# Encoder chunks of a two-way LSTM written out, and side work moved between its half steps

**Trace summary.** How to read it: one execution, slowest core, us unless ns; L and a number is a source line. 1 busy time by engine, 2 the same in 40 slices (tenths; PEclk the granted TensorE clock), 3 DMA queues, 4 the chain that set the end, 5 groups by cost and what they waited for, 6 DMA issues and landing times.

```text
span 711.5 us, 29259 instructions
## 1 busy us (share of the span) xinstructions
PE 554.8 (78%) x10362; PEld 459.8 (65%) x10362; DVE 505.7 (71%) x3823; ACT 308.6 (43%) x1942; POOL 79.3 (11%) x275
## 2 busy tenths in 40 slices
PE   6998999878888888888886577777777777777774
PEld 5766878767777777777765455555555555555553
DVE  5787898997777877777776556555655555555667
ACT  3676554555555555555553233333333333333331
POOL 7674011000000000000000010011011011011000
PEclk9997555555555555555555555555555555555555
DMA  8990000000000000000000000000000000000000
GB/s 334 393 398 14 3 4 2 4 3 4 2 1 0 0 0 0 0 0 0 0 2 2 2 1 1 0 0 0 0 0 0 0 0 0 0 0 0 1 1 24
DMA packets 5844, 21.34 MB, mean 30 GB/s; under 512 B 2641, under 2 KB 2771, under 8 KB 3734
## 3 DMA queue, kind: packets, MB, share of 16 engines
q1 hardware_dynamic: 4214, 19.79, 7.1%
q0 software_dynamic: 768, 0.53, 0.3%
q10 hardware_dynamic: 800, 0.20, 0.1%
HBM read 19.99 MB, written 0.39 MB: 29 GB/s over the span
## 4 chain that ended last, share of the span: by engine, by line
DVE 35%; PE 33%; ACT 17%; issue 8%; POOL 5%; DMA 1%; DVEq 0%; ACTq 0%; POOLq 0%
PE zA L518 17%; ACT p_x L1114 11%; DVE prod L1496 8%; DVE G L1502 8%; DVE ha L1515 6%; ACT G L1106 6%; PE p_a L518 5%; DVE H L1516 4%; DVE hb L1521 4%; PE p_b L518 3%; PE p_x L518 3%; DVE dec_sub L1527 2%; POOL emb L407 2%; PE p_t L518 2%; PE p_small L518 2%
## 5 line engine op out<-in xcount | busy, mean ns | idle before, releaser
L1114 ACT ACTIVATE p_x<-G 128x8 f32<-128x8 f32 x576 | 104.1, 181 | 218.0 <-DVE G L1502 218.0
L1496 DVE SCALAR_TENSOR_TENSOR prod<-G 128x16 f32<-128x16 f32 x576 | 101.2, 176 | 75.1 <-ACT G L1106 72.3
L1106 ACT ACTIVATE G<-zA 128x24 f32<-128x24 f32 x384 | 73.1, 190 | 142.6 <-PE zA L518 141.9
L1515 DVE TENSOR_TENSOR ha<-osc,p_x 128x8 f16<-128x8 f32 x384 | 62.3, 162 | 50.2 <-ACT p_x L1114 48.1
L1502 DVE SCALAR_TENSOR_TENSOR G<-prod 128x8 f32<-128x8 f32 x576 | 96.0, 167 | 0.0
L518 PE MATMUL zA<-dec_sub,Ua 128*128 128x8 f16 x576 | 56.8, 175 | 47.5 <-DVE dec_sub L1527 47.2
L518 PEld LDWEIGHTS zA<-dec_sub,Ua 128*128 128x128 f16 x576 | 40.5, 104 | 75.0 <-DVE dec_sub L1527 73.8
L518 PE MATMUL zA<-ha,Ua 128*128 128x8 f16 x573 | 56.6, 175 | 24.9 <-DVE ha L1515 22.9
L518 PE MATMUL p_a<-ha,Ua 128*128 128x8 f16 x573 | 56.4, 174 | 22.8 <-DVE ha L1515 21.6
L518 PE MATMUL zA<-zcs,ident 128*128 128x24 f16 x384 | 44.3, 192 | 37.6 <-ACT G L1106 36.6
L1527 DVE TENSOR_TENSOR dec_sub<-osc,p_x 128x8 f16<-128x8 f32 x192 | 32.5, 169 | 47.3 <-ACT p_x L1114 47.3
(11 more groups left out here) (311 smaller groups left out, 1945.0 us busy)
## 6 DMA issues: line engine op xcount, KB each, us to landing
X<-xg SPq DMA_DIRECT2D x8, 1024.0 KB, 12.7
XT<-xt SPq DMA_DIRECT2D x8, 1024.0 KB, 14.2
ca<-packa SPq DMA_DIRECT2D x2, 512.0 KB, 15.0
ca<-packa SPq DMA_DIRECT2D x1, 768.0 KB, 15.2
ca<-packa SPq DMA_DIRECT2D x1, 264.5 KB, 3.0
emb<-table,hidx POOLq DMA_INDIRECT x16, 6.3
ca<-packa SPq DMA_DIRECT2D x1, 221.5 KB, 15.3
out<-fin SPq DMA_DIRECT2D x2, 96.0 KB, 1.9
```

What stands on the lines that cost most here:

```text
L1106: act.activation(G[d][:, par, 1:4, :], z_bank[d][:, zp * 3 * B:(zp + 1) * 3 * B].rearrange("p (g b) -> p g b", g=3), ACT.Tanh, scale=Z_ACT ...
L1114: act.activation(tc[d] if out is None else out, G[d][:, 1 - par, 0, :], ACT.Tanh, scale=0.5).then_inc(L["tanhc"][d], 1)
L1496: v.scalar_tensor_tensor(prod[d][:, :, :], G[d][:, par, 2:4, :], 1.0, G[d][:, par, 0:2, :], ALU.add, ALU.mult).then_inc(L["prod"][d], 1)
L1515: v.tensor_tensor(ha[d][:, :], osc[d][:, :], tc[d], ALU.mult).then_inc(L["ha"][d], 1)
```

**Timings so far.**

| what | value |
|---|---|
| median of 3 runs | 713.45 us |
| the profiled execution, its own time | 713.28 us |
| its span | 711.5 us |
| PE busy | 554.8 us (78%) |
| DVE busy | 505.7 us (71%) |
| ACT busy | 308.6 us (43%) |
| granted TensorE clock over the encoder (80 to 400 us) | 0.50 |
| DVE busy of 20 us, 140 to 160 us (decoder's weights beside) | 19.02 |
| DVE busy of 20 us, 300 to 320 us (no pieces beside) | 15.73 |
| one text square on ScalarE (L1096), with its accumulator read | 0.33 + 0.19 us |

**Reference program.**

```python
h = tok(x)                                    # patch attention, 64 tokens of width 64
h = concatenate([h, txt(x_txt)], axis=1)      # 192 tokens
h = h + attn(layernorm(h))
h = h + ffn(layernorm(h))                     # rank the tokens, gelu MLP on the best half

def attn(x):                                  # B = 8, T = 192, hidden 128
    h_fwd = lstm(x @ Wf + bf, Uf)             # last state of each direction
    h_bwd = lstm(x @ Wb + bb, Ub, reverse=True)
    rep = broadcast(concatenate([h_fwd, h_bwd]))
    return lstm(rep @ Wd + bd, Ud, return_sequences=True) @ Wo + bo

def step(d, c, h):                            # i, f, g, o from x @ W + b + h @ U
    c = sigmoid(f) * c + sigmoid(i) * tanh(g)
    h = sigmoid(o) * tanh(c)
```

**Patch.** The `Fori` loops of the encoder on TensorE, VectorE and ScalarE become Python loops, so that every chunk is written out; the decoder's loops stay. In the first four chunks the pieces of the late strips, of the early text and of the late image chunks are in other half steps. The squares of the late image chunks and of the early text are done on VectorE (for the image a copy from PSUM and a product, for the text a centring, a product and a sum) in place of ScalarE's Square with accumulator, and the scaling of the early text is four instructions in place of eight.

```diff
-        CENTRE_AT = {EARLY: (19, 20), EARLY + 1: (53, 54)}
-        SPREAD_AT = {EARLY: (34, 35), EARLY + 1: (67, 68)}
+        CENTRE_AT = {EARLY: (5, 6), EARLY + 1: (65, 66)}
+        SQUARE_AT = {EARLY: 8, EARLY + 1: 66}
+        VAR_AT = {EARLY: 14, EARLY + 1: 70}
+        ROOT_AT = {EARLY: 17, EARLY + 1: 70}
+        SPREAD_AT = {EARLY: (41, 42), EARLY + 1: (85, 86)}
...
-        HIGH_AT, LOW_AT = 85, 97
+        HIGH_AT, LOW_AT = 94, 106
...
# TensorE
-            PIXEL_AT = (18, 21, 22, 25, 26, 29, 30, 33)
+            LAST_PROBS_AT = (7, 8, 11, 12)
+            ATTN_AT = (10, 13, 17, 18, 21, 22)
+            PIXEL_AT = (25, 26, 29, 30, 33, 34, 37, 38)
+            LAST_ATTN_AT = (49, 50, 53, 54, 57, 58)
+            NORMAL_AT = (56, 59, 60, 63)
+            RAW_AT = (64, 67, 68, 71)
+            EARLY_RAW_AT = (80, 83, 84, 87)
...
-                elif hs in range(5, 9):
-                    last_probs_out(hs - 5)
-                elif hs in range(12, 18):
-                    late_attn_out(AHEAD, hs - 12, p_x1)
+                elif hs in LAST_PROBS_AT:
+                    last_probs_out(LAST_PROBS_AT.index(hs))
+                elif hs in ATTN_AT:
+                    late_attn_out(AHEAD, ATTN_AT.index(hs), p_x1)
...
-                elif hs in range(39, 43):
-                    late_sums_out(STRIPS - 1, hs - 39)
-                elif hs in (43, 44):
-                    late_attn_out(STRIPS - 1, hs - 43, p_b)
-                elif hs in range(47, 51):
-                    late_attn_out(STRIPS - 1, hs - 45, p_b)
-                elif hs in range(58, 62):
-                    k = 61 - hs
+                elif hs in range(44, 48):
+                    late_sums_out(STRIPS - 1, hs - 44)
+                elif hs in LAST_ATTN_AT:
+                    late_attn_out(STRIPS - 1, LAST_ATTN_AT.index(hs), p_b)
+                elif hs in NORMAL_AT:
+                    k = 3 - NORMAL_AT.index(hs)
...
-            with pe.Fori(BESIDE_CHUNKS, CHUNKS - 1) as c:
+            for c in range(BESIDE_CHUNKS, CHUNKS - 1):
                 enc_body(c, True)
...
# ScalarE
-            SQUARED_AT = (18, 19, 21, 22)
-
-            def beside(hs):
-
-                if hs in SQUARED_AT:
-                    k = SQUARED_AT.index(hs)
-                    if k == 0:
-                        act.wait_ge(S["tmean"], 2)
-                    act.activation(txt_sq[:, k, :], txt[:, k, :], ACT.Square, bias=tmean[:, k:k + 1],
-                                   accum_out=tssq[:, k:k + 1]).then_inc(S["esq"], 1)
-                for c in LATE:
-                    q = c - EARLY
-                    if hs == CENTRE_AT[c][1] + (0 if q == 0 else 1):
-                        act.wait_ge(S["cen"], 2 + q)
-                        act.activation(sqT[:, c * CC:c * CC + CC], p_t[0:D, 0:CC], ACT.Square).then_inc(S["sq"], 1)
...
             for c in range(BESIDE_CHUNKS):
-                enc_body(c, beside)
-            with act.Fori(BESIDE_CHUNKS, CHUNKS) as c:
+                enc_body(c)
+            for c in range(BESIDE_CHUNKS, CHUNKS):
                 enc_body(c)
...
# VectorE
+            def early_centred(k):
+                if k == 0:
+                    v.wait_ge(S["tmean"], 2)
+                v.tensor_scalar(txtn[:, k, :], txt[:, k, :], tmean[:, k:k + 1], None, ALU.add).then_inc(S["ecen"], 1)
+
+            def early_squares(j):
+                v.wait_ge(S["ecen"], 2 * j + 2)
+                c = slice(2 * j, 2 * j + 2)
+                v.tensor_tensor(txt_sq[:, c, :], txtn[:, c, :], txtn[:, c, :], ALU.mult).then_inc(S["esq"], 1)
+
+            def early_sums(j):
+                v.wait_ge(S["esq"], j + 1)
+                text_squares(2 * j, 2 * j + 2).then_inc(S["esums"], 1)
+
+            def early_scaled(k):
+                if k == 0:
+                    v.wait_ge(S["enewton"], 12)
+                ins = v.tensor_scalar(txt2[:, k, :, :], txtn[:, k:k + 1, :].broadcast_to([128, 2, D]), troot[:, k:k + 1],
+                                      None, ALU.mult)
+                if k == 3:
+                    ins.then_inc(S["txtn"], 1)
...
-            SCALED_AT = (41, 46, 47, 48, 49, 52, 53, 54)
-            COPIED_AT = (67, 68, 73, 74)
-            TEXT_AT = (62, 63, 64, 65, 66, 75, 76, 77)
+            SCALED_AT = (46, 51, 52, 53)
+            TEXT_AT = (63, 64, 65, 68, 69, 78, 79, 80)
+            SEED_AT = (33, 34, 35, 36)
...
-                elif hs in range(9, 13):
-                    last_probs(hs - 9)
...
+                elif hs in range(12, 16):
+                    last_probs(hs - 12)
+                elif hs in (23, 24):
+                    tokens_part(AHEAD, hs - 23, p_x1)
+                elif hs in range(25, 29):
+                    early_centred(hs - 25)
+                elif hs in (29, 30):
+                    early_squares(hs - 29)
+                elif hs in (31, 32):
+                    early_sums(hs - 31)
...
-                elif hs in range(33, 37):
-                    last_sums(hs - 33)
-                elif hs in range(42, 46):
-                    sums_part(STRIPS - 1, hs - 42)
+                elif hs in range(38, 42):
+                    last_sums(hs - 38)
+                elif hs in range(47, 51):
+                    sums_part(STRIPS - 1, hs - 47)
...
+                    if hs == SQUARE_AT[c]:
+                        v.wait_ge(S["cen"], 2 + q)
+                        v.tensor_copy(sqT[:, cols], p_t[0:D, 0:CC]).then_inc(S["sq_in"], 1)
+                    elif hs == SQUARE_AT[c] + 1:
+                        v.wait_ge(S["sq_in"], 1 + q)
+                        v.tensor_tensor(sqT[:, cols], sqT[:, cols], sqT[:, cols], ALU.mult).then_inc(S["sq"], 1)
...
-            with v.Fori(BESIDE_CHUNKS, CHUNKS - 1) as c:
+            for c in range(BESIDE_CHUNKS, CHUNKS - 1):
                 enc_body(c, True)
             enc_body(CHUNKS - 1, False)
```

More of the change, by code:

```diff
@@ L227, in build @@
             "tmul tsum tmean tcen tsq tssq tvar tnewton txtn tn_mm spread first_h ud_hi ud_lo lat zc zcs "
-            "iseed inewton eseed enewton esq f_mm h2 fcen fsq cenc fvar varp vseed newton fbc xn "
+            "iseed inewton eseed enewton sq_in ecen esq esums f_mm h2 fcen fsq cenc fvar varp vseed newton fbc xn "
             "r_mm wrow u_mm usq uin2 uth ug y2_mm bt at ab_mm ab wc_mm wcol equal beats lead chunk16 tail_root rank keep fin out"
@@ L742, in beside @@
                         ins.then_inc(S["tn_mm"], 1)
[L743 to L746, removed]
+                elif hs in RAW_AT:
+                    text_raw(1, RAW_AT.index(hs))
+                elif hs in EARLY_RAW_AT:
+                    text_raw(0, EARLY_RAW_AT.index(hs))
                 for c in LATE:
@@ L759, in beside @@
                             ins.then_inc(S["cen"], 1)
-                    elif hs == CENTRE_AT[c][1] + 3:
+                    elif hs == VAR_AT[c]:
                         pe.wait_ge(S["sq"], 2 + q)
@@ L1248, in early_seed @@
                 if m == 0:
-                    v.wait_ge(S["esq"], 4)
+                    v.wait_ge(S["esums"], 2)
                     v.tensor_scalar(tvar[:, c], tssq[:, c], 1.0 / D, EPS, ALU.mult, ALU.add).then_inc(S["eseed"], 1)
@@ L1434, in beside @@
                     sums_part(AHEAD, hs - 4)
-                elif hs == 8:
+                elif hs == 21:
                     recips(STRIPS - 1)
-                elif hs in range(9, 13):
-                    last_probs(hs - 9)
-                elif hs in range(13, 17):
-                    k = hs - 13
+                elif hs in (10, 11, 16, 22):
+                    k = (10, 11, 16, 22).index(hs)
                     if k == 0:
@@ L1445, in beside @@
                         ins.then_inc(S["tsum"], 1)
[L1446 to L1449, removed]
-                elif hs in range(33, 37):
-                    last_sums(hs - 33)
-                elif hs in range(42, 46):
-                    sums_part(STRIPS - 1, hs - 42)
-                elif hs in SCALED_AT:
[L1455 to L1464, removed]
+                elif hs in range(12, 16):
[8 more added lines that the diff above has]
+                    early_sums(hs - 31)
+                elif hs in SEED_AT:
+                    early_seed(SEED_AT.index(hs))
+                elif hs in range(38, 42):
+                    last_sums(hs - 38)
+                elif hs in range(47, 51):
+                    sums_part(STRIPS - 1, hs - 47)
+                elif hs in SCALED_AT:
+                    early_scaled(SCALED_AT.index(hs))
+                elif hs in (59, 60):
+                    tokens_part(STRIPS - 1, hs - 59, p_b)
                 elif hs in TEXT_AT:
@@ L1470, in beside @@
                         text_low(3 - n // 2, p_x1)
[L1471 to L1474, removed]
+                elif hs in range(74, 78):
+                    text_copy(1, hs - 74)
+                elif hs in range(90, 94):
+                    text_copy(0, hs - 90)
                 elif hs in range(HIGH_AT, HIGH_AT + WEIGHT_PIECES):
```

(6 more changed lines are left out.)

**Forecast.** The prediction took the encoder's closed loop of TensorE, tanh, cell and tanh as the bound. Loops -2.7, squares -0.9 and moved pieces -1.3 sum to -4.9, giving 708.5 us, range 706.0 to 711.2.

**After the run.** Faster: a run takes 0.55% less time than it did.

The changed kernel takes 709.62 us (median of 5 runs, 709.32 to 710.76) against 713.45: 3.8 us less, ratio 0.9945, 95% interval 0.9929 to 0.9960. The forecast was 708.5 in a range of 706.0 to 711.2.

What follows compares the result with a forecast made beforehand.

Steps and rivals of the forecast that it cites:

- The loop term: Encoder's looped stretch: eight back edges on the closing path, about 0.35 us each, vanish when written out: -2.7 us.
- the quiet pace: Encoder's last 5 quiet half steps: 0.814 us each; 383 at that pace would take 311.8 us, against 320.1.
- I expect no new cost: Encoder loops written out: straight code adds nothing, since the first four chunks, already written out, run quietly near their end.
- The rival of one stall at every chunk border: Seven new straight-code chunks stall for loading, about 1 us each: 7 against 4.9, 715.6 us; chance of slower 0.04.
- The pieces' places: First four chunks: moving pieces to other half steps saves about half of ScalarE's 2.7 us wait for TensorE: -1.3.
- The squares: First four chunks, squares moved to VectorE: text saves 1.0, image about 0.4, VectorE gives back 0.5: -0.9 us.

**Why the prediction was right, and where its terms were off.**

The measured outcome, 3.8 us faster (709.62 us against 713.45), has two causes that add. In the stretch that was a loop, the borders between chunks no longer hold the recurrence: with all loops put back the kernel took 711.47 us, 1.85 more, and half steps 127 to 383 (chunks 4 to 11, counted from 0) took 211.4 us in place of 209.6. The moved pieces give the rest: with the loops put back, the first four chunks still took 106.4 us against 108.8 before, 2.4 less. The forecast had both parts and their mechanisms; its sizes were off both ways, and part of the closeness of its sum is luck: 0.9 too much for the loops stands against 0.4 too little for the pieces.

- **The loop term was mis-sized: 2.7 forecast, 1.8 measured.** The forecast took the excess of the loop's half steps over the quiet pace, about 0.35 us for an edge, counted eight edges and expected straight code to cost nothing. Counted at each border and the two half steps behind it, over 0.814, the kernel before lost 2.4 us at seven borders (0.33 to 0.43 each, but 0.20 at the last, where only ScalarE's loop went on); the entry to the loop took 0.81 us and cost nothing. In the changed kernel none of the 2.4 is left. So the price of an edge was fair and the count one too high. The step that failed is "I expect no new cost". VectorE's straight code stops it for 0.17 to 0.3 us about every 18 half steps (`ha` 0.46 us after VectorE fell idle, where 0.16 is usual): outside the borders, long half steps of this stretch lost 1.7 us in the changed kernel and 0.9 before. Together that makes 1.6, and the rest to 1.8 lies in the quiet half steps. With VectorE back in its loop those stops went from its second pass on, and the median was 708.98 us; with VectorE alone written out they stayed. The evidence lay in the trace before: half step 122, in the written-out part with no large piece beside it, took 0.98 us (start 166.97, next 167.95), and half step 366, behind the loop, 1.06. The few quiet half steps at the end of the encoder do not show it.
- **The rival of one stall at every chunk border, 1 us each, did not come.** No row gave that price, and a border in the changed kernel takes 0.81 us (222.82 to 223.63). The stops are smaller, elsewhere, and VectorE's alone. They go with the transfer of its code: each of the ten in chunks 4 to 11 has one 8.2 KB packet of an instruction queue right behind it, both are absent from the second pass of a loop on VectorE to its end, and both shift when its instructions change. What VectorE does in the stop is not shown: the packet starts only after the stop (211.51 against 210.85 us), so the stop is no wait for that packet. The Trainium skill, Runtime: NRT & Kernel Launch, Instruction fetch mechanics, says that an engine streams its straight code block by block and that crossing a block is mostly hidden. Here the crossings, if that is what the stops are, show in the pace in ten of fourteen cases, with 0.04 to 0.26 us. The same section says that a taken branch whose target isn't in the window already loaded forces a fetch. Between 220 and 360 us the kernel before moved no packet at all, so its 0.2 us edges were no such fetch.
- **The edge was put down to no engine, and it takes two.** TensorE alone written out left 210.8 us for the stretch and ScalarE alone 211.1, against 211.4 with three loops, but both together 209.3. At the borders alone 2.3 and 2.2 us were left of 2.4, and 0.8 with both. The edges of the two, 0.2 us each, run at the same time, so each hides the other; the 0.8 is VectorE's edge, which reaches the half step behind the border.
- **The pieces' places: 1.3 forecast, about 1.7 left.** ScalarE's waits for TensorE in the first four chunks fell from 2.7 to 1.0 us, 1.7, more than the half that was forecast. 1.7 is also what is left of the 2.4 us when the squares' share is taken off, but that remainder holds the shorter scaling of the text and VectorE's stops too, which no run parts from it.
- **The squares: 0.9 forecast, 0.7 measured.** With the squares put back on ScalarE the first four chunks took 107.0 us against 106.3. The medians, 710.39 against 709.62, point the same way, but their intervals overlap. The forecast was 1.0 for four text squares and 0.4 for the image squares, less 0.5 for VectorE's added work. The four text squares cost 0.9 in their half steps; the image squares cost the same on either engine, and the text's products and sums cost VectorE nothing that shows. The two terms that failed, 0.4 and 0.5, nearly cancel, which is luck.

Sum by the traces: 1.8 + 2.5 = 4.3 us less in the encoder, where 4.9 were forecast; the medians show 3.8, with an interval of 2.9 to 5.1. About 4 us are still lost in the encoder against its quiet pace (315.9 us for 383 half steps, 311.8 at 0.814).

**What to carry to other kernels.**

In a closed loop over several engines, price a loop's back edge by what holds the border, and count the borders one by one: where engines loop in step their edges can lie at the same time, and writing out one of them shows little until the others follow (0.6 and 0.4 us alone, 2.1 together here). Write out only the engines whose edge holds the loop, since straight code can have a price of its own: here VectorE's had, and with its loop kept the encoder was as short (315.6 us against 315.9). Before forecasting that straight code is free, look for periodic long steps in a stretch that is already straight, and count them over the whole stretch.

**What the runs showed that was not expected.**

- VectorE in straight code stood still for 0.17 to 0.3 us at intervals of 18 or 37 half steps, each time with an 8.2 KB packet of an instruction queue right behind; TensorE and ScalarE, written out as well, showed no such stops in the pace (with VectorE looping, every half step of chunks 5 to 10 but the two behind each border is within 0.84 us).
- A stop comes without a transfer of its own queue under way: half step 366 of the kernel before took 1.06 us, the queue's packet started at 369.72 us, after VectorE had gone on at 369.05, and the one before that at 196 us.
- The encoder's start varied between 62.4 and 64.1 us among executions of kernels with the same code ahead of it, so a span of one execution is no measure for a change of 4 us here.
- A row that says "0.25 <-PE" was ScalarE's own back edge: the matmuls had ended 0.29 us before.
